# Graph attention with stacked scores: sixteen pairs written out for each engine instead of a loop over pairs of pairs

## The chip, the cores and the metric

The kernel runs on one core of a Trainium2 chip. A core has five engines, each with its own instruction stream: TensorE (PE in the profile, PEld for its weight loads), VectorE (DVE), ScalarE (ACT), GpSimd (POOL) and SyncE (SP), which here only issues DMAs. They meet through semaphores. The metric is the device time of one launch in microseconds; every time below is in microseconds unless marked ns.

## The reference

One graph attention layer with a residual and a layer norm, on 32 graphs of 256 nodes with 384 features, six heads of 64. All arithmetic is float32.

```python
q, k, v = (heads(x @ W + b) for W, b in ((Wq, bq), (Wk, bk), (Wv, bv)))
scores = einsum('bhqd,bhkd->bhqk', q, k) / sqrt(64)
probs = softmax(scores + where(adj, 0.0, -9e15)[:, None])
ctx = einsum('bhqk,bhkd->bhqd', probs, v)        # back to (32, 256, 384)
out = layernorm(x + (ctx @ Wf + bf))
```

`x` is (32, 256, 384), `adj` a boolean (32, 256, 256), the weights 384 by 384.

## The kernel before, in words

**Tiling.** The 32 graphs are worked as 16 pairs (`PAIRS`), two graphs of 256 tokens side by side, so a pair is 512 tokens wide. A product that needs float32 accuracy is made of three products of numbers split into a high and a low part (`split_product`, line 702). For the scores the low parts of q and k are stacked by DMA beside the high parts (`stack_heads`, lines 303 to 306), so that one matmul contracts over 128 rows.

**One pair.** A pair is worked in six units `u` (three groups of two heads, two graphs). Each unit makes scores (PE, line 720), adds the mask and takes a row minimum (DVE, line 569), takes exponentials and their sums (ACT, line 445), inverts the sums (DVE, line 577), scales the probabilities (POOL, line 373), turns them (PE, line 733), copies them out of PSUM (ACT, line 454) and multiplies by v (PE, line 750). Between these steps stand pieces of other pairs: transposes of x for the pair after next (line 762), the q, k and v projections of the next pair, the output projection of the pair before. The table `WORK` says which piece stands in which unit, and in which of eight PSUM banks it lands. `take` on ACT (lines 472, 482, 486) and on DVE (lines 608, 614, 624) empties these banks.

**What sets the order.** Everything is written by hand in program order, engine by engine. Each engine has a function `turn(i)` that writes one pair, and calls the helper `turns` (lines 133 to 141), which says how the pairs follow each other. Before, `turns` writes pairs 0 and 1 out, then a loop on that engine (`Fori`) of six rounds with two pairs in its body (pairs 2 to 13), then pairs 14 and 15. So the jump back to the top of the body is taken five times on each engine, once every two pairs; the sixth time the engine goes on behind the loop. Two pairs are in the body because buffers alternate by pair. Engines loop each on its own, with no common barrier. In the loop a semaphore's target depends on the loop register, so each such wait has register arithmetic ahead of it and, in the helper `hold` (lines 59 to 65), a `nop` behind it. In pairs written out the target is a constant, and `hold` is a plain wait.

**The way from one pair to the next.** The last steps on DVE in unit 5 are the low part of the context (line 581), the last `take` of x (line 608) and of the output projection (line 624). Then comes unit 0 of the next pair with the four masked score tiles (line 569). ACT's exponentials (line 445) wait for these, and ACT's and DVE's `take` of q (lines 482, 614) stand behind the first of them. PE waits for that `take` before it puts the next output projection in bank 0.

Of the kernel before, what the change touches and what calls it, by code (L numbers as in the profile page):

```python
# [67 lines left out]
def graph_attention(nc, x, adj, wq, bq, wk, bk, wv, bv, wf, bf, out):  # L68
# [7 lines left out]
    PAIRS = B // 2  # L76
# [55 lines left out]

    def turns(eng, turn):

        turn(Pair(0, 0))
        turn(Pair(0, 1))
        with eng.Fori(1, PAIRS // 2 - 1) as m:
            turn(Pair(m, 0))
            turn(Pair(m, 1))
        turn(Pair(0, PAIRS - 2))  # L140
        turn(Pair(0, PAIRS - 1))

    with ExitStack() as ctx:
        def sb(name, shape, dt):
# [134 lines left out]
        def _(sp):  # L279
# [63 lines left out]
            for n in range(4):  # L343
                sp.wait_ge(w_ready[n], 1)
            turns(sp, turn)
            last = Pair(0, PAIRS - 1)
            store(last.plus(-1))
# [9 lines left out]
        def _(pool):  # L357
# [67 lines left out]
            split_low(WV)  # L425
            pool.wait_ge(bias_loaded, 64)
            turns(pool, turn)
            last = Pair(0, PAIRS - 1)
            make_rstd(last.plus(-1))
# [4 lines left out]
        def _(act):  # L434
# [109 lines left out]
            copy_turned(first, 0)  # L544
            exps(first, 1)
            turns(act, turn)
            copy_turned(Pair(0, PAIRS - 1), UNITS - 1)
            for g in range(2):
# [363 lines left out]
```

## Time and profile before

| What | Time |
|---|---|
| median of 3 runs | 763.33 us (762.37 to 763.93) |
| the profiled execution | 762.24 us |
| its span, first to last instruction | 760.4 us |
| mean granted TensorE clock in it | 0.979 of full |

| Engine | busy, share of the span | instructions |
|---|---|---|
| PE | 714.1 us, 94% | 4512 |
| PE weight load | 619.1 us, 81% | 4512 |
| ACT | 444.8 us, 58% | 1222 |
| DVE | 391.5 us, 51% | 1316 |
| POOL | 288.3 us, 38% | 522 |

Register, branch and semaphore instructions are not counted as busy. The chain that ended last lies 80% on PE and 6% under "issue", which is time in which an engine waited for nothing that the profile shows. The queues called "instruction" in the list of DMA queues carry the engines' own code.

### The profile page before, as it was taken

Reading aid. Unit: us, or ns where it says so; the run is one execution under the profiler, and the core shown is the slowest. Engines: PE = TensorE matmul, PEld = TensorE weight load, DVE = VectorE, ACT = ScalarE, POOL = GpSimd, SP = SyncE. Lnnn points to the kernel's source line nnn. Section 1 sums busy time; section 2 is a strip of 40 time slices with the busy share of each in tenths; the row PEclk is TensorE's granted clock in tenths of the full one; section 3 lists DMA queues with packets and bytes.
Section 4 is the critical chain, followed back from the end, with each engine's and each line's share of the span. In section 5 each row is a group of like instructions: output and inputs, shape, how many; then the busy total and the mean of one; then the engine's idle time right before and its main releaser. Section 6 shows DMA issues by size and latency. Waiting matters only on the chain.

```text
span 760.4 us, 15425 instructions
## 1 busy us (share of the span) xinstructions
PE 714.1 (94%) x4512; PEld 619.1 (81%) x4512; DVE 391.5 (51%) x1316; ACT 444.8 (58%) x1222; POOL 288.3 (38%) x522
## 2 busy tenths in 40 slices
PE   5879999999979999799998999889997999999995
PEld 4768788888868888688887888778886888898884
DVE  3233545565535645455553555555454555555576
ACT  3446766666546655466555666456564575666662
POOL 1221343343423443253432533335332443434663
PEclk9989999999999999999998999999999999999998
DMA  7783857666645676547764476655756567467403
GB/s 224 166 214 86 199 139 179 162 174 159 174 118 141 178 175 165 124 121 201 178 176 117 104 199 168 175 125 134 187 142 175 125 155 189 119 159 179 128 15 112
DMA packets 66526, 117.11 MB, mean 154 GB/s; under 512 B 16656, under 2 KB 41872, under 8 KB 66448
## 3 DMA queue, kind: packets, MB, share of 16 engines
q1 hardware_dynamic: 66048, 115.77, 60.8%
q14 instruction: 64, 0.52, 0.2%
q10 hardware_dynamic: 400, 0.59, 0.2%
q8 instruction: 14, 0.23, 0.1%
HBM read 28.25 MB, written 12.58 MB: 54 GB/s over the span
## 4 chain that ended last, share of the span: by engine, by line
PE 80%; issue 6%; ACT 6%; DVE 3%; DMA 1%; POOL 1%; SPq 1%; DVEq 0%; ACTq 0%; POOLq 0%
PE proj_bank L702 46%; PE score_bank L720 11%; PE ctx_bank L750 10%; PE turned_bank L733 9%; ACT probs L445 3%; PE proj_bank L762 2%; DMA x_raw<-in_x_dram 1%; PE turned_bank L702 1%; ACT probs_t L454 1%; ACT ctx_high L458 1%; ACT xt_high L472 1%; DVE qk_flat L614 1%; DMA adj_raw<-in_adj_dram 1%; ACT qk_flat L482 1%; POOL probs L373 1%
## 5 line engine op out<-in xcount | busy, mean ns | idle before, releaser
L373 POOL TENSOR_SCALAR probs<-probs,inv_col 128x256 f32<-128x256 f32 x384 | 181.7, 491 | 413.8 <-DVE inv_col L577 413.6
L445 ACT ACTIVATE probs<-probs,low_col 128x256 f32<-128x256 f32 x384 | 192.1, 502 | 152.5 <-DVE low_col L569 152.5
L569 DVE CUSTOM_DVE_ANT_0 probs<-score_bank,mask 128x256 f32<-128x256 f32 x384 | 140.0, 420 | 58.3 <-PE score_bank L720 36.9
L720 PEld LDWEIGHTS score_bank<-qk_stack 128*128 128x128 f32 x768 | 103.6, 193 | 12.5 <-issue 12.2
L720 PE MATMUL score_bank<-qk_stack 128*128 128x256 f32 x768 | 112.2, 289 | 0.0
L454 ACT COPY probs_t<-turned_bank 128x512 f32<-128x512 f32 x192 | 101.3, 577 | 4.9 <-PE turned_bank L733 4.9
L733 PE MATMUL turned_bank<-ident,probs 128*128 128x128 f32 x768 | 101.3, 275 | 2.5 <-POOL probs L373 2.4
L733 PEld LDWEIGHTS turned_bank<-ident,probs 128*128 128x128 f32 x768 | 89.9, 141 | 10.4 <-POOL probs L373 3.6
L750 PE MATMUL ctx_bank<-probs_t,v_sb 128*64 128x256 f32 x760 | 92.6, 385 | 0.0
L702 PE MATMUL proj_bank<-xt_high,w_high 128*128 128x512 f32 x276 | 85.3, 418 | 2.9 <-DVE xt_low L608 1.2
L702 PE MATMUL proj_bank<-w_high,ctx_high 128*128 128x384 f32 x180 | 66.5, 370 | 22.0 <-DVE qk_flat L614 22.0
L581 DVE SCALAR_TENSOR_TENSOR ctx_low<-ctx_bank,bv_col,ctx_high 128x512 fp32r<-128x512 f32 x47 | 35.3, 751 | 88.0 <-ACT ctx_high L458 88.0
L702 PE MATMUL proj_bank<-xt_low,w_high 128*128 128x512 f32 x276 | 79.4, 397 | 0.0
L702 PE MATMUL proj_bank<-xt_high,w_low 128*128 128x512 f32 x276 | 78.4, 393 | 0.0
L445 ACT ACTIVATION_READ_ACCUMULATOR probs<-probs,low_col 128x1 f32 x384 | 72.4, 189 | 7.5 <-issue 7.5
L750 PEld LDWEIGHTS ctx_bank<-probs_t,v_sb 128*64 128x64 f32 x760 | 50.3, 136 | 30.9 <-issue 10.4
L614 DVE SCALAR_TENSOR_TENSOR qk_flat<-proj_bank,bq_col,qk_flat 128x512 fp32r<-128x512 f32 x46 | 34.6, 751 | 68.6 <-ACT qk_flat L482 68.6
L458 ACT ACTIVATE ctx_high<-ctx_bank,bv_col 128x512 fp32r<-128x512 f32 x47 | 32.4, 689 | 54.5 <-PE ctx_bank L750 54.5
L702 PE MATMUL proj_bank<-w_high,xt_high 128*128 128x384 f32 x186 | 63.9, 344 | 0.0
L702 PE MATMUL proj_bank<-w_high,ctx_low 128*128 128x384 f32 x180 | 63.5, 353 | 0.0
L702 PE MATMUL proj_bank<-w_low,ctx_high 128*128 128x384 f32 x180 | 63.3, 352 | 0.0
L702 PEld LDWEIGHTS proj_bank<-xt_low,w_high 128*128 128x128 f32 x276 | 53.0, 192 | 12.5
(100 smaller groups left out, 1002.2 us busy)
## 6 DMA issues: line engine op xcount, KB each, us to landing
qk_stack<-qk_flat SPq DMA_DIRECT2D x96, 384.0 KB, 4.3
qk_stack<-qk_flat SPq DMA_DIRECT2D x288, 128.0 KB, 3.8
x_raw<-in_x_dram SPq DMA_DIRECT2D x16, 768.0 KB, 4.8
out_dram<-y_sb SPq DMA_DIRECT2D x15, 768.0 KB, 3.7
resid<-in_x_dram SPq DMA_DIRECT2D x14, 768.0 KB, 4.6
adj_raw<-in_adj_dram SPq DMA_DIRECT2D x16, 128.0 KB, 4.7
out_dram<-y_sb SPq DMA_DIRECT2D x4, 192.0 KB, 1.9
y_sb<-in_L_gnn_Wq_dram ACTq DMA_DIRECT2D x1, 576.0 KB, 6.5
```

The source lines that it names most:

```text
L373: nc.gpsimd.tensor_scalar(tile, tile, inv_col[:, at:at + 1], 1.0, ALU.mult, ALU.mult).then_inc(scaled, 1)
L445: nc.scalar.activation(tile, tile, ACT.Exp, bias=low_col[:, at:at + 1], scale=-1.0, accum_out=sum_col[:, at:at + 1]).then_inc(exp_done, 1)
L454: nc.scalar.copy(probs_t[:, turned_slot(i, u), h], turned_bank[h][:]).then_inc(pt_ready, 1)
L458: nc.scalar.activation(ctx_high[:, i.par, c], ctx_bank[:], ACT.Identity, bias=bv_col[:, c:c + 1]).then_inc(ctx_high_ready, 1)
L569: nc.vector.tensor_tensor_reduce(out=probs[:, u % 2, k], in0=score_bank[(2 * u + h) % 3][:, q * S:(q + 1) * S], in1=mask[:, i.par, (u % 2) ...
L581: nc.vector.scalar_tensor_tensor(out=ctx_low[:, i.par, c], in0=ctx_bank[:], scalar=bv_col[:, c:c + 1], in1=ctx_high[:, i.par, c].bitcast(F ...
L614: nc.vector.scalar_tensor_tensor(out=qk_flat[:, slot, low], in0=proj_bank[bank][:], scalar=column[:, n:n + 1], in1=qk_flat[:, slot, high]. ...
L702: last = nc.tensor.matmul(bank_ap, stationary, moving, start=(n == 0), stop=(n == len(terms) - 1))
L720: mm = nc.tensor.matmul(banks[h][:, q * S:(q + 1) * S], qk_stack[:, c, h, 0, rows], qk_stack[:, c, h, part, keys], start=part == 1, stop=p ...
L733: mm = nc.tensor.transpose(turned_bank[h][:, at:at + P], probs[:, u % 2, h * QT + q, k * P:(k + 1) * P], ident[:])
L750: mm = nc.tensor.matmul(bank[d, g * S:(g + 1) * S], v_sb[:, i.par, g * QT + k, feats], probs_t[:, turned_slot(i, u), h, k * S:(k + 1) * S] ...
L762: mm = nc.tensor.transpose(full[:, t * P:(t + 1) * P], x_raw[:, j.par, t, tokens], ident[:])
```

## The change

`turns` now writes all sixteen pairs out, on every engine, with `turn(Pair(0, p))` for p from 0 to 15. Nothing else is edited. The tables, tiles, semaphores and the order of data instructions stay. The pairs 2 to 13 now take the branches for `isinstance(i.m, int)` in `turn`, which for these numbers write the same steps, with constant targets in the waits.

```diff
     def turns(eng, turn):
 
-        turn(Pair(0, 0))
-        turn(Pair(0, 1))
-        with eng.Fori(1, PAIRS // 2 - 1) as m:
-            turn(Pair(m, 0))
-            turn(Pair(m, 1))
-        turn(Pair(0, PAIRS - 2))
-        turn(Pair(0, PAIRS - 1))
+        for p in range(PAIRS):
+            turn(Pair(0, p))
```

The file is five lines shorter, so L564 after is L569 before. On DVE, at the end of the second pair of the loop's body, stands before:

```order
L577 RECIPROCAL inv_col<-sum_col 128x4
L580 REGISTER_ALU
L581 SCALAR_TENSOR_TENSOR ctx_low<-ctx_bank,bv_col,ctx_high 128x512
L607 REGISTER_ALU
L608 TENSOR_TENSOR xt_low<-proj_bank,xt_high 128x512
L622 REGISTER_ALU
L624 TENSOR_TENSOR y_sb<-proj_bank,resid 128x384
L137 REGISTER_ALU
L137 COMPARE_AND_BRANCH
```

and behind that branch either the top of the body or pair 14. At the end of each of these pairs DVE has after the change (here between pairs 3 and 4):

```order
L572 RECIPROCAL inv_col<-sum_col 128x4
L576 SCALAR_TENSOR_TENSOR ctx_low<-ctx_bank,bv_col,ctx_high 128x512
L603 TENSOR_TENSOR xt_low<-proj_bank,xt_high 128x512
L619 TENSOR_TENSOR y_sb<-proj_bank,resid 128x384
L564 ISA probs,low_col<-score_bank,mask 128x256
L564 ISA low_col 128x1
```

The data instructions stand in the same order. The register arithmetic and the branch are gone, and the next pair's first score tile follows directly. On ACT the end of the body reads before:

```order
L458 ACTIVATE ctx_high<-ctx_bank,bv_col 128x512
L471 REGISTER_ALU
L472 CAST xt_high<-proj_bank 128x512
L137 REGISTER_ALU
L137 COMPARE_AND_BRANCH
L445 ACTIVATE probs,sum_col<-probs,low_col 128x256 x3
L482 ACTIVATE qk_flat<-proj_bank,bq_col 128x512
```

where the last two rows are those of pair 14, behind the loop. What moved is the same as on DVE: only the register and branch instructions go. The code itself is longer: listed with runs of equal instructions merged, DVE's has 515 rows before and 1158 after, PE's 750 and 1713, ACT's 353 and 557.

## Rows read from the trace of the kernel before

**Rows 1.** The page, busy time by engine: us (share of the span) xinstructions.
```profile
PE 714.1 (94%) x4512; PEld 619.1 (81%) x4512; DVE 391.5 (51%) x1316; ACT 444.8 (58%) x1222; POOL 288.3 (38%) x522
```
**Rows 2.** The waits: engine, line <- releaser: us in total, times, longest.
```profile
PE proj_bank L702 <- DVE qk_flat L614: 22.6, 6, 4.7
DVE probs L569 <- issue: 21.4, 5, 4.4
...
ACT probs L445 <- issue: 7.5, 5, 1.7
```
**Rows 3.** The timeline at the first jump back: start, us, instruction, [idle before <-releaser].
```profile
206.58 0.55 DVE L624 TENSOR_TENSOR y_sb<-proj_bank,resid 128x384 f32<-128x384 f32 x1
...
211.50 0.42 DVE L569 CUSTOM_DVE_ANT_0 probs<-score_bank,mask 128x256 f32<-128x256 f32 x1 [4.37 <-issue]
...
214.22 0.20 ACT L445 ACTIVATION_READ_ACCUMULATOR probs<-probs,low_col 128x1 f32 x1 [1.75 <-issue]
...
216.02 0.75 DVE L614 SCALAR_TENSOR_TENSOR qk_flat<-proj_bank,bq_col,qk_flat 128x512 fp32r<-128x512 f32 x1 [3.05 <-ACT qk_flat L482]
...
216.82 0.45 PE L702 MATMUL proj_bank<-w_high,ctx_high 128*128 128x384 f32 x1 [4.74 <-DVE qk_flat L614]
```
**Rows 4.** The timeline of DVE between the body's two pairs, and at the loop's exit.
```profile
163.15 0.55 DVE L624 TENSOR_TENSOR y_sb<-proj_bank,resid 128x384 f32<-128x384 f32 x1
163.61 0.41 DVE L569 CUSTOM_DVE_ANT_0 probs<-score_bank,mask 128x256 f32<-128x256 f32 x1
...
672.62 0.55 DVE L624 TENSOR_TENSOR y_sb<-proj_bank,resid 128x384 f32<-128x384 f32 x1
673.08 0.41 DVE L569 CUSTOM_DVE_ANT_0 probs<-score_bank,mask 128x256 f32<-128x256 f32 x1
```
**Rows 5.** The chain in order of time, one and the same piece of work: start, us, what.
```profile
137.74 3.64 PE proj_bank L702 x18
...
231.14 3.64 PE proj_bank L702 x18
...
603.78 3.64 PE proj_bank L702 x18
...
690.64 3.64 PE proj_bank L702 x18
```
**Rows 6.** The chain, scores and output projection: undisturbed, then behind the jump.
```profile
170.23 0.96 PE score_bank L720 x8
171.19 1.57 PE proj_bank L702 x9
...
216.82 2.97 PE proj_bank L702 x9
219.79 1.36 PE score_bank L720 x8
```
**Rows 7.** Windows: stretch, us, busy (x) of PE, PEld, DVE, ACT, POOL, PEclk, DMA, GB/s.
```profile
110.00:206.00 96.00, 96.00 (x632) 83.72 (x631) 52.98 (x178) 61.38 (x169) 40.13 (x73) 1.00 0.65 161
...
217.40:219.90 2.50, 2.50 (x10) 2.50 (x9) 0.75 (x2) 0.62 (x2) 2.08 (x5) 0.50 0.00 0
```
**Rows 8.** DMA queues that carry code, whole span: packets, MB, share of 16 engines.
```profile
q14 instruction: 64, 0.52, 0.2%
...
q8 instruction: 14, 0.23, 0.1%
```
**Rows 9.** The same queues in the window 110 to 206.
```profile
q8 instruction: 5, 0.08, 0.3%
q14 instruction: 5, 0.04, 0.1%
```
**Rows 10.** The same in 206 to 213, around a jump back; q8 has no row there.
```profile
q14 instruction: 5, 0.04, 2.1%
```
**Rows 11.** The same in 300 to 393, one round of the loop; q8 has no row there.
```profile
q14 instruction: 10, 0.08, 0.3%
```

## The prediction, made before the changed kernel ran

> **What bounds the kernel now.** I read the busy times first. PE is busy for 714.1 of 760.4 us and nobody else for more than 58% [rows 1], so time can only come from PE's gaps or from a slower clock on it. There are about 46 us of gaps.
>
> Next the waits. Two rows stand out because they have no releaser and occur exactly five times: DVE before its first score tile (21.4 us in five, the longest 4.4) and ACT in its exponentials (7.5 us in five, the longest 1.7). PE's waits for DVE's `take` of q come to 22.6 us in six, the longest 4.7 [rows 2]. The loop jumps back five times.
>
> The timeline at the first jump shows how they hang together [rows 3]. DVE starts its last operation of the body at 206.58 (0.55 us), then nothing until 211.50: 4.37 us without a releaser, at the very place where the branch stands in its order. ACT loses another 1.75 us the same way behind its first exponential. So DVE's `take` of q comes only at 216.02, and PE, which had independent work until 212.08, about 5 us into DVE's gap, stands idle for 4.74 us until 216.82. The same sequence of DVE operations without a taken jump is in the trace twice as a control: between the two pairs of the body (163.15, then 163.61) and at the exit of the loop, where the branch is passed but not taken (672.62, then 673.08) [rows 4]. In both the score tile follows with no gap. So it is neither the pair boundary, nor the register arithmetic, nor the compare instruction: it is the jump.
>
> The queues that carry code say why. In 96 us of straight running, the first pass through the body among it, q14 carried 5 packets [rows 9]. In the 7 us around the first jump it carried 5 as well [rows 10], and 10 in each later round [rows 11]. Code that had just been executed is fetched again. q8 carried 5 packets in the straight part [rows 9] and none in the windows of later rounds; I read it as PE's queue, whose body stays resident, and PE has no gap of its own at the jump.
>
> The Trainium skill speaks of this on its page "Runtime: NRT & Kernel Launch", section "Instruction fetch mechanics": sequential code is fetched ahead while the current block runs, but a taken branch whose target is outside the two-block window has to wait for its block. The trace agrees on both halves (no gap at 163 and 673, 4.37 us at 206.58).
>
> **The change part by part.**
>
> *The five jumps go.* To price one I take the same piece of work (18 projection matmuls) at the same place in the body [rows 5]. From 603.78 to 690.64, two pairs with the exit and no jump, is 86.86 us. From 137.74 to 231.14, two pairs with a jump, is 93.40, so that jump costs 6.54. From 137.74 to 603.78 are five rounds with five jumps: 466.04 − 5 × 86.86 = 31.74 us, 6.35 each.
>
> The 6.54 is more than PE's 4.74 us of idling, and the rest is in the rows too. Behind the gap nine matmuls take 2.97 us where they take 1.57 undisturbed, and the scores 1.36 where they take 0.96 [rows 6]. That is 1.40 + 0.40 = 1.80, and 4.74 + 1.80 = 6.54. The granted clock in that stretch is 0.50, the lower level of 1.2 GHz, against 1.00 in the dense stretch before [rows 7]. Both parts go with the gap.
>
> *What is late next, once the jump is free?* Nothing on PE's path: between 110 and 206 PE is busy for 96.00 of 96.00 us at clock 1.00 [rows 7], and this stretch holds the same data instructions in the same order. Nor can the gain be larger than the stalls, since those 96 us have no gap left to close.
>
> *Register arithmetic and nops go.* On ACT and DVE they stand ahead of many waits. In the dense stretch they are all there and PE has no gap, so I take 0. The lower bound is no gain, since they cover no idle time of PE there; the upper is none either, as nothing is added. SP loses its nops also, and its DMAs keep their order; PE is dense with it as it is.
>
> *More code has to come in.* This is the only thing that the change adds. Ten pairs (434.3 us of work) that ran from code fetched again or resident become straight code. At the rate of the straight stretch, 5 packets of each queue in 96 us [rows 9], they need 434.3 × 5 / 96 = 23 on each. q8 would go from 14 packets [rows 8] to about 37; q14 loses five rounds of about 10 and gains 23, so from 64 to about 37. The lower bound of the cost is 0, which is what the straight stretch paid: PE 96.00 of 96.00 busy while 10 packets came in, with the DMA engines 65% busy. The upper bound for one late packet is a stall like the jump's, 6.35 us. I take 0, since the row that shows the very operation is the dense one, and keep one such stall in the range.
>
> *Head and tail* (up to 137.74, and from 690.64 on) keep their code.
>
> Sum: 762.24 − 31.74 = 730.50 us for the profiled execution, with a span of about 728.7. The median of the runs stands 1.09 us above that execution, so I predict 731.6 for the median.
>
> **The rivals.**
>
> *The stall is not the jump's.* It comes every second pair for a reason that survives, such as a buffer of the even pairs, and the change doesn't do what it says. Then the time stays at 763.3. For it: the profile gives no releaser, so the cause is inferred. Against it: the exit at 672.62 ends the same odd pair and has no gap [rows 4], and the packets of q14 gather at the jump [rows 10]. The same section of the skill's runtime page supports this rival by its sizes: it gives two blocks of 256 instructions to every engine but PE, and DVE's body, with about 220 of the 515 rows of its order, would lie inside. Then no fetch would be due, and the cause would be another one, with 763.3 as the result. But by rows 8 a packet of q14 is 0.52 MB / 64 = 8.1 KB, half of the page's block, and packets do come at the jump. The measurement decides. I give this rival 3%.
>
> *Straight code arrives late, and it becomes slower.* Place: PE. It goes through its code fastest, and from q8 it needs 23 further packets where in the loop it needed none. If its fetch-ahead slips when a packet falls into a burst of x, residual and stacking DMAs, PE itself stands still, in a stretch without slack. Price: a stall as at the jump, 6.35 us each, so all 23 late would give 23 × 6.35 − 31.7 = +114, about 878 us. It decides from the fifth late packet on (5 × 6.35 = 31.75 cancels the gain). For it: the DMA engines are already 65% busy [rows 7]. Against it: the 5 of q8 between 110 and 206 came while PE lost nothing [rows 7, 9]. 3%.
>
> *Now and then a packet is late.* One to four of them on DVE, ACT or PE cost 6.35 each: 738 to 757 us. DVE and ACT have slack between packets, so most late ones would be hidden. 6%.
>
> *Everything as computed*: 88%. Since the stalls go as a whole or not at all, its own width is only the scatter of the runs (1.6 us between the three) and some tenths for where PE's work falls: 730 to 734.
>
> **How the numbers follow.** Forecast 731.6. The range for 8 in 10 is 729.0 to 738.0: the forecast with its scatter, plus one late packet. Below 729 PE has no gap to give. A difference of under 0.2% (1.5 us) can't be told from none for this kernel. Faster: 88% + 6% = 94%. Same: the first rival, 3%. Slower: the second, 3%.
>
> **What would show it.** In the profile after: no wait of DVE before its score tiles with "issue" as releaser, and none of ACT; PE's wait for DVE's `take` of q down from 22.6 us to the one outside the loop; the distance between the same pieces of work 86.9 us for every two pairs from 137.74 on; PE's clock row at full in all slices between the head and the tail; q8 near 37 packets and q14 near 37; PE's busy time lower than 714.1 by about 9 us (five times 1.80) and its share up to about 97%. The forecast is wrong if the gaps of 4.4 us remain at every second pair (first rival), if new "issue" waits turn up on PE or spread over the pairs (the others), or if PE, now dense from 137.74 to about 659 (690.64 less 31.74) where a loop round broke its run every two pairs, is granted less than 1.00.

## The result, and the profile after

The changed kernel takes 729.77 us (median of 4 runs, 728.59 to 730.56) against 762.85 us in the same series. The ratio is 0.957, with a 95% interval of 0.9541 to 0.9598: 33 us less, 4.3%. The forecast was 731.6, with 729.0 to 738.0 as its range.

From the page of the profile after: busy time by engine, the granted TensorE clock in 40 slices (in tenths of full speed), and the code queues.

```profile
span 727.6 us, 13262 instructions
...
PE 703.4 (97%) x4512; PEld 610.6 (84%) x4512; DVE 389.6 (54%) x1316; ACT 445.5 (61%) x1222; POOL 290.4 (40%) x522
...
PEclk9989999999999999999999999999999999999999
...
q8 instruction: 36, 0.59, 0.3%
...
q14 instruction: 31, 0.25, 0.1%
```

The clock row of before had drops in the middle too:

```profile
PEclk9989999999999999999998999999999999999998
```

PE does the same 4512 matmuls in 703.4 us in place of 714.1 [rows 1]: the slow stretches behind the gaps are gone. PE's queue q8 carries 36 packets in place of 14, and q14, the queue of the others, 31 in place of 64 [rows 8].

The waits after, those that answer to rows 2 (engine, line <- releaser: us in total, times, longest). The rows with "issue" for DVE's score tile and ACT's exponentials no longer exist; these are left:

```profile
ACT probs L440 <- DVE low_col L564: 123.3, 95, 2.2
...
PE proj_bank L697 <- DVE qk_flat L609: 0.6, 1, 0.6
```

ACT's longest wait for DVE is 2.2 us; in the trace of before it was 6.2. PE's wait for DVE's `take` of q, 22.6 us in six before [rows 2], is down to 0.6 us, once. The timeline of DVE where the first jump was:

```profile
205.47 0.55 DVE L619 TENSOR_TENSOR y_sb<-proj_bank,resid 128x384 f32<-128x384 f32 x1
205.93 0.41 DVE L564 CUSTOM_DVE_ANT_0 probs<-score_bank,mask 128x256 f32<-128x256 f32 x1
...
208.80 0.75 DVE L609 SCALAR_TENSOR_TENSOR qk_flat<-proj_bank,bq_col,qk_flat 128x512 fp32r<-128x512 f32 x1 [1.41 <-ACT qk_flat L477]
```

The score tile follows at once, as it did in the controls [rows 4], and DVE takes q at 208.80 where it was 216.02 [rows 3]. A window over the whole middle (us, busy of PE, PEld, DVE, ACT, POOL, clock, DMA share, GB/s) and the piece of work of rows 5 in the chain:

```profile
81.00:660.00 579.00, 579.00 (x3758) 504.01 (x3757) 317.68 (x1084) 367.85 (x1021) 237.75 (x427) 1.00 0.66 166
```

```profile
136.63 3.64 PE proj_bank L697 x18
...
657.83 3.64 PE proj_bank L697 x18
```

PE is busy without a gap for 579 us at full clock. Between the two pieces lie 521.20 us, six rounds of 86.87, where [rows 5] show 690.64 − 137.74 = 552.90. That is 31.70 of the 32.87 us between the two profiled executions (762.24 and 729.37). The head is 1.11 us shorter (136.63 against 137.74), which the change doesn't touch, and the tail is the same (69.77 and 69.76). The head scatters by more than that: the same piece of work two places earlier in the chain, ahead of the first jump and of every loop's entry, starts between 106.69 and 109.28 in the fourteen traces of this document, with loops or without.

### The profile page after: what moved, and what is told of

The parts are those of the page before. It is cut to its first block, busy times and chain, and to the rows that moved or that the text cites. A ratio compares the mean times of both kernels' runs of the same rounds, so it can differ in the third digit from the quotient of the medians.

```text
span 727.6 us, 13262 instructions
## 1 busy us (share of the span) xinstructions
PE 703.4 (97%) x4512; PEld 610.6 (84%) x4512; DVE 389.6 (54%) x1316; ACT 445.5 (61%) x1222; POOL 290.4 (40%) x522
## 4 chain that ended last, share of the span: by engine, by line
PE 91%; ACT 3%; DVE 2%; DMA 2%; SPq 1%; POOL 1%; issue 1%; POOLq 0%; DVEq 0%
PE proj_bank L697 51%; PE score_bank L715 12%; PE ctx_bank L745 12%; PE turned_bank L728 11%; PE proj_bank L757 3%; ACT probs L440 1%; DMA x_raw<-in_x_dram 1%; PE turned_bank L697 1%; DMA adj_raw<-in_adj_dram 1%; DVE stats L626 1%; PE score_bank L855 0%; POOL probs L368 0%; ACT w_high L432 0%; SPq L300 0%; POOL w_low L373 0%
## 5 line engine op out<-in xcount | busy, mean ns | idle before, releaser
L368 POOL TENSOR_SCALAR probs<-probs,inv_col 128x256 f32<-128x256 f32 x384 | 183.7, 498 | 380.6 <-DVE inv_col L572 380.4
L564 DVE CUSTOM_DVE_ANT_0 probs<-score_bank,mask 128x256 f32<-128x256 f32 x384 | 139.4, 420 | 36.0 <-PE score_bank L715 36.0
L715 PEld LDWEIGHTS score_bank<-qk_stack 128*128 128x128 f32 x768 | 101.3, 189 | 12.4 <-issue 12.1
L715 PE MATMUL score_bank<-qk_stack 128*128 128x256 f32 x768 | 110.4, 286 | 0.0
L697 PE MATMUL proj_bank<-w_high,ctx_high 128*128 128x384 f32 x180 | 63.1, 351 | 0.0
L697 PE MATMUL proj_bank<-w_high,xt_low 128*128 128x384 f32 x186 | 62.7, 337 | 0.0
L697 PE MATMUL proj_bank<-w_low,xt_high 128*128 128x384 f32 x186 | 62.4, 336 | 0.0
```

The costliest lines, as they stand in the source:

```text
L368: nc.gpsimd.tensor_scalar(tile, tile, inv_col[:, at:at + 1], 1.0, ALU.mult, ALU.mult).then_inc(scaled, 1)
L564: nc.vector.tensor_tensor_reduce(out=probs[:, u % 2, k], in0=score_bank[(2 * u + h) % 3][:, q * S:(q + 1) * S], in1=mask[:, i.par, (u % 2) ...
L697: last = nc.tensor.matmul(bank_ap, stationary, moving, start=(n == 0), stop=(n == len(terms) - 1))
L715: mm = nc.tensor.matmul(banks[h][:, q * S:(q + 1) * S], qk_stack[:, c, h, 0, rows], qk_stack[:, c, h, part, keys], start=part == 1, stop=p ...
```

## The experiments

Each starts from the changed kernel. `turns` is also told its engine's name, and a constant `LOOPED` says on which engines the old loop stands again. Its body is that of before. The first four ask which engine's jump costs what. The kernel before, run again beside them in three series, took 761.97, 763.31 and 762.68 us, so that times of different series can be compared to about 1 us.

**The loop on DVE alone.**

```diff
+    LOOPED = ('dve',)
+
+    def turns(eng, turn, name):
+
+        if name not in LOOPED:
+            for p in range(PAIRS):
+                turn(Pair(0, p))
+            return
         turn(Pair(0, 0))
         turn(Pair(0, 1))
```

(Shown against the kernel before; the loop's lines follow unchanged.)

> The loop of six rounds stands on DVE alone; the other four engines have all sixteen pairs written out. Straight code takes 729.8 us, the loop on every engine 762.9. Theory (each engine fetches its own code again after its own jump, and DVE's and ACT's stalls add up on PE's path): the gap of about 4.4 us before DVE's first score tile comes back five times, ACT shows no stall of its own. After straight code DVE takes q 2.87 us after its first score tile (208.80 - 205.93), so with that tile at 211.50 PE would start again near 215.2 in place of 216.82: idle about 3.1 us in place of 4.74, and with the slow clock's 1.8 behind it 4.9 us a jump, 729.8 + 24.6 = 754. Rival A (DVE's jump alone makes the whole loss): 762. Rival B (ACT's fetch, which is hidden behind DVE's in the first trace, is what lasts longest): DVE's share is small, 740 to 750. Code packets of q14: 31 plus five times 2 to 4.

Measured 748.36 us (747.74 to 749.71): 18.6 more than straight code, some 6 less than the theory's 754 and inside rival B's band. q14 carried 49 packets, as expected. Timeline at the first jump, DVE and PE:

```profile
205.78 0.55 DVE L630 TENSOR_TENSOR y_sb<-proj_bank,resid 128x384 f32<-128x384 f32 x1
210.79 0.42 DVE L575 CUSTOM_DVE_ANT_0 probs<-score_bank,mask 128x256 f32<-128x256 f32 x1 [4.46 <-issue]
...
214.26 0.44 PE L708 MATMUL proj_bank<-w_high,ctx_high 128*128 128x384 f32 x1 [2.97 <-DVE qk_flat L620]
```

DVE's gap is the full 4.46 us, but ACT follows without a stall, so PE idles for 2.97 us in place of 4.74. At the five jumps it idles for 2.97, 3.02, 2.92, 2.33 and 2.95 us, near the 3.1 expected. What the expectation had wrong is the slow clock: it put 1.8 us of it behind every jump, and the clock fell only behind the second, third and fifth (last section). By the distance between equal pieces of work the five jumps cost 3.23, 4.80, 4.70, 2.57 and 4.73 us, in place of 4.9 each.

**The loop on ACT alone** (the same edit with `LOOPED = ('act',)`).

> The loop stands on ACT alone. In the trace of before ACT ends its last operation of the body at 205.75 and gets on only at 214.22, behind one exponential at 211.97 that waited for DVE. Theory as predicted (ACT adds 1.75 us to DVE's stall): without DVE's stall ACT's 1.75 is hidden, since PE has about 5 us of other work: 730 us, within 0.5%. Rival B (ACT's own fetch takes from 205.75 to 214.22, about 8.5 us, and alone suffices): PE stands still as long as before, 6.35 us a jump, 729.8 + 31.7 = 761.5 us, and the trace shows about 8 us of issue on ACT. Rival A (DVE alone matters): 730.

Measured 758.69 us (754.71 to 761.73), q14 at 50: 28.9 more. ACT's jump alone costs nearly all that the loop on every engine costs, and the expectation from the prediction's theory (730) failed. PE idles for 3.8 to 4.1 us at each jump, and the clock falls behind all five. Timeline at the first jump, ACT, then DVE:

```profile
204.68 0.59 ACT L478 CAST xt_high<-proj_bank 128x512 fp32r<-128x512 f32 x1
208.69 0.51 ACT L451 ACTIVATE probs<-probs,low_col 128x256 f32<-128x256 f32 x1 [3.41 <-DVE low_col L575]
212.83 0.20 ACT L451 ACTIVATION_READ_ACCUMULATOR probs<-probs,low_col 128x1 f32 x1 [3.63 <-issue]
...
206.90 0.08 DVE L575 DVE_READ_ACCUMULATOR2_ANT low_col<- 128x1 f32 x1
```

The first of ACT's waits is put down to DVE's `low_col`. But DVE had it at 206.98, 1.7 us before ACT started. So both of ACT's waits are read as waits for its code, one of 3.4 us and behind it one of 3.6, with a single exponential between them. In the trace of before the first hid behind DVE's gap, and only the second had a row.

**The loop on PE, SP and POOL.**

> The loop stands on PE, SP and POOL; DVE and ACT have their pairs written out. Theory (PE's body stays resident, and what POOL and SP lose is hidden): 729.8 us within 0.3%, q8 back to 14 packets from 36, q14 31 or fewer. Rival (a taken jump itself costs several us on any engine): PE has no slack, so five jumps at 4.4 us and more give 752 us or above.

Measured 730.13 us (728.69 to 730.86), q8 back at 14 packets, q14 at 27. These three loops cost nothing.

**Short jumps on DVE.** The compiler drops the nop, so the short loop consists of its counter and its branch.

```diff
             turn(Pair(0, p))
+            if name == 'dve' and 1 <= p < PAIRS - 2:
+                with eng.Fori(0, 2):
+                    eng.nop(nofuse=True)
```

> All sixteen pairs are written out, and on DVE a loop of two rounds with one nop in it stands behind each of the pairs 1 to 13: thirteen taken jumps on DVE, each to code that was just run. Theory (the cost is the fetch of code that is gone, not the jump): 729.8 us within 0.3%, no issue waits over 1 us. Rival (any taken jump empties the engine's code and costs 4.4 us): a gap of 4 us or more before the first score tile of thirteen pairs, over 780 us (729.8 + 13 x 4.9 = 793).

Measured 730.23 us (729.33 to 731.09), q14 at 31 packets. Thirteen taken jumps cost nothing. A jump costs only where it leads to code that is gone.

The two arrivals on ACT, with one instruction between them, suggested that the border of a piece of code lies just behind the top of the body.

**ACT's loop eight instructions later.**

```diff
         turn(Pair(0, 1))
+        for _ in range(8 if name == 'act' else 0):
+            eng.wait_ge(bias_loaded, 64)      # long fulfilled
+            eng.nop(nofuse=True)
         with eng.Fori(1, PAIRS // 2 - 1) as m:
```

> As the loop on ACT alone, with eight waits that are long fulfilled ahead of the loop, so that ACT's code lies eight instructions later. The loop on ACT alone took 758.7 us. Its trace shows two arrivals behind each jump: the first exponential at 208.69 (3.4 us after the last operation), its read of the accumulator at 212.83, another 3.6 us on: as if the border of a piece of code lay behind the first two instructions of the body. Theory (two fetches one behind the other, because of where the body's top lies in its piece): with the top moved over the border one fetch of about 3.4 us is left, ACT's 3.6 us of issue behind the exponential goes, DVE takes q near 211 and PE has other work until 211.6: 730 to 733 us. Rival (ACT's fetch takes 8 us whatever the place): 758.7 us as before. Packets of q14 about as before, 50.

Measured 729.01 us (728.22 to 730.33): eight idle instructions give back the whole 29 us. ("Fulfilled" or idle waits are waits whose semaphore reached its value long ago.) The time lies just under the expected band, and the reason given was wrong: not one of the two fetches went, but both. q14 carried 25 packets, fewer than straight code's 31 and half of the 50 before. Timeline of ACT at the jump:

```profile
204.12 0.59 ACT L481 CAST xt_high<-proj_bank 128x512 fp32r<-128x512 f32 x1
206.46 0.51 ACT L454 ACTIVATE probs<-probs,low_col 128x256 f32<-128x256 f32 x1 [1.75 <-DVE low_col L578]
206.88 0.19 ACT L454 ACTIVATION_READ_ACCUMULATOR probs<-probs,low_col 128x1 f32 x1
```

**All loops, ACT's eight instructions later.**

> The kernel before (loop on every engine) with the same eight fulfilled waits ahead of ACT's loop and nothing else. Theory: ACT's second fetch goes and DVE's single gap of 4.4 us sets the time, as with the loop on DVE alone: 748 us, within 2. Rival (with all engines fetching at once the places don't matter, or ACT's second fetch comes back behind DVE's): 762.

Measured 751.3 us (748.95 to 752.18), q14 at 40: DVE's gap sets the time (five "issue" waits, 22.9 us in all, the longest 4.8). That is 3 us above the expected 748 and outside its band of 2.

**POOL's body made longer**, by 60 and by 180 fulfilled waits at the end of the body.

> The loop stands on POOL alone and its body is made longer by 60 fulfilled waits, from 110 to 170 instructions in the built program. With loops on PE, SP and POOL q14 had 27 packets, so POOL's body of 110 was not fetched again. ACT's body (219 and 48 reads of an accumulator) and DVE's (293) were. Theory (a body stays as long as it fits in about two pieces of 8 KB): 170 still fits, q14 near 31 and 730 us. If a piece fetched ahead pushes the top out, the packets rise by about 4 per jump already here, to 50.

> The same with 180 waits, 290 instructions, about DVE's size. Theory: POOL's body is fetched again after each of five jumps, so q14 rises from about 31 by some 20 to 25, and POOL gets on about 4 us after the jump; POOL has slack there, 730 to 735 us. Rival (the length of the body has nothing to do with it): q14 near 31.

One run each: 728.84 us with q14 at 29, and 745.62 us with q14 at 30. The longer body is as long as DVE's and was not fetched again, so length alone doesn't decide, and the expectation of 20 to 25 more packets failed. Its 16 us more are the waits themselves: POOL stands still for about 9.9 us at the end of each of the six rounds, 55 ns for each of 180 (five rows under "issue" with 49.1 us, and one of 10.3 put down to DVE). From the results on the three engines (ACT 267 instructions, fetched again at one place and not eight later; POOL 290, not; DVE 293, fetched again) a new theory was made: pieces of 128 instructions, of which three stay. The lengths are those of the built programs. It was put to four tests.

**DVE's loop forty instructions later** (as above, with 40 waits for `'dve'`).

> As the loop on DVE alone (748.4 us, q14 49 packets), with 40 fulfilled waits ahead of DVE's loop. The eight waits on ACT took away not one of its two fetches but all (729.0 us, q14 25), and POOL's body of 290 instructions was not fetched again (q14 30). New theory: what counts is how many pieces of 8 KB, 128 instructions each by the packets' size and the counts, the body touches. Three pieces stay, four don't. Taking ACT's border (behind two instructions of the body) as a multiple of 128, DVE's body begins at about place 99 of a piece, and 99 + 293 = 392 is over 3 x 128 = 384: four pieces. Moved by 40 it begins at about place 11 and touches three: no fetch, no issue wait, 729.8 us within 0.3%, q14 near 25. Rival (DVE's body of 293 is too long wherever it lies, more than 256): 748 us, q14 near 49.

Measured 730.09 us (729.91 to 732.24), q14 at 25, no "issue" wait. As the theory had it.

**All loops, both shifted**: the kernel before with 48 idle waits.

> The kernel before, loop on every engine, with eight fulfilled waits ahead of ACT's loop and forty ahead of DVE's. New theory (no body touches more than three pieces): the whole loss of the loop goes, 729.8 us within 0.3%, with q8 at 14 packets and q14 at 64 - 49 = about 15 to 16. Rival (the length decides on DVE): 748 to 751 us.

Measured 731.87 us (730.41 to 732.46), ratio to before 0.9592 (0.9563 to 0.962), where straight code has 0.957. The code queues:

```profile
q8 instruction: 14, 0.23, 0.1%
...
q14 instruction: 15, 0.12, 0.0%
```

The loop's loss is gone with the loop in place, and 29 packets of code do what straight code does with 67. About 2 us above straight code are left. In its chain the first piece of the loop comes at 139.75 where it was 136.63 after the change, and from there all rounds are 86.87. Of these 3.12 us, 1.53 are there before the loop is entered (109.28 against 107.75), inside the scatter of the head. The other 1.59 are the price of the forty waits on DVE, paid once. The run with the loop on DVE alone and the same forty waits shows the same: 30.48 us between these two pieces, where straight code and ACT's eight waits alone have 28.88 and 28.87. DVE's score tile behind the waits comes late, and PE idles for it, 1.34 us in both runs. Here the run with the loop on DVE alone, at the loop's entry:

```profile
124.37 0.44 PE L711 MATMUL proj_bank<-w_high,ctx_high 128*128 128x384 f32 x1 [1.34 <-DVE qk_flat L623]
```

**POOL's long body moved by 90 instructions**, from three pieces to four.

> POOL's looped body of 290 instructions (with its 180 waits) again, which had 30 packets on q14 and took 745.6 us because of the waits' own time, now with 90 waits ahead of the loop, so that it begins at about place 103 of a piece: 103 + 290 = 393, four pieces. New theory: now it is fetched again at each of five jumps, q14 rises by 20 to 25 to about 50 to 55, and the time by 10 us or more, since POOL is already late at the jump. Rival (POOL keeps its code whatever the place): q14 30 or 31 and about 746 us.

One run: 775.19 us, q14 at 56 where it was 30. POOL has six "issue" waits, 81.2 us in all. The first jump and, last, the exit of the loop, where the 180 waits are passed and no jump is taken:

```profile
220.40 1.84 POOL L385 TENSOR_SCALAR probs<-probs,inv_col 128x256 f32<-128x256 f32 x4 [14.28 <-issue]
...
693.56 1.84 POOL L385 TENSOR_SCALAR probs<-probs,inv_col 128x256 f32<-128x256 f32 x4 [10.00 <-issue]
```

The same body at another place is fetched again: the five jumps show 14.2 to 14.3 us and the exit 10.0, so the jump adds 4.2 to 4.3.

**The eight waits behind ACT's loop** in place of ahead of it.

> The loop on ACT alone, with the eight fulfilled waits behind the loop in place of ahead of it, so that the place of its body is that of the first run (758.7 us). New theory (the place counts): 758.7 us within 0.4%, q14 about 50. Rival (the waits help by something else than the place): 729 us.

Measured 756.94 us (753.17 to 759.59), q14 at 50. The two waits are back, 3.49 and 3.60 us behind the first jump, and alike behind three more; behind the second jump they are 1.74 (no longer than without a loop) and 2.35 us, and PE idles there for only 0.89. It is the place that counts, not the waits.

## Why the prediction was right, point by point

- **The price of the five jumps** (31.74 us) held to 0.04 us. What carried it was the comparison inside one trace, the same piece of work with and without a jump, since it takes in whatever hangs on the jump, known or not. It holds for this one execution: its five jumps cost 6.5, 5.9, 7.1, 6.1 and 6.0 us, and other executions of the kernel before differ by the scatter of their jumps.
- **Idle time plus slow clock** (4.74 + 1.80): between 137.74 and 690.64 PE was busy for 530.88 of 552.90 us before, so 22.0 of the 31.7 us were idle time and 9.7 the slow clock, where 5 × 1.80 = 9 were expected. Its busy time over the whole span fell by 10.7 us. The clock is full through the middle.
- **The number for the median** was 1.8 us too high, and neither part of that is the change's: 1.1 us is the head, and 0.7 is what was added to get from the profiled execution to the median (1.09 us, where it was 0.40 after).
- **Nothing late next, nothing for the register arithmetic**: PE 579.00 of 579.00 us.
- **The code that comes in straight costs nothing**: held. q8 was forecast at 37 and had 36. q14 was forecast at 37 and had 31. The rate of 5 packets in 96 us was too coarse; the same window after the change has 4.
- **"It is the jump"** holds for the place and not for the cause. Thirteen other jumps were free, and so were the same five once the body lay elsewhere.
- **ACT's share was read wrongly.** The prediction put DVE's 4.37 us first and added 1.75 for ACT. Alone, DVE costs 18.6 us, ACT 28.9 and both together 33, not 47.5: the two run side by side, and the slower one, ACT with two fetches in a row, sets the end. Had only DVE's loop been written out, the gain would have been about 4 us of 33. The sum was right because it rested on no such split.
- **The first rival** (the stall is not the jump's) fell. What spoke for it were the sizes on the page "Runtime: NRT & Kernel Launch" of the Trainium skill, section "Instruction fetch mechanics", two blocks of 256 instructions. The prediction took DVE's body for about 220 rows that would lie inside them. In the built program it is 293 instructions, and whether two such blocks hold it depends on where it begins. Put a border of such blocks where ACT's two arrivals have one: then each of the three bodies that were fetched again would touch three blocks (ACT's, DVE's and POOL's moved one) and each that stayed would touch two. So the tests of the place fit the Trainium skill's two blocks of 256 as well as three pieces of 128. What speaks for the smaller pieces is the packets. On DVE the looped program (forty instructions later) and the straight one differ by 769 instructions and by 6 packets (25 against 31), so a packet is 128 instructions. And a jump brought five packets of q14 per engine (24 to 26 for five jumps: 49 against 25, 50 against 25, 40 against 15, 56 against 30), one more than the four pieces of the body, where three whole blocks would be six. No run separates the two readings by the time.
- **The second and third rivals** (late packets) didn't show: no "issue" wait on DVE or ACT, none above 1.5 us on PE's weight loads outside the first load of x.

## What to carry to other kernels

An "issue" gap that comes back once per round at the top of a loop was a fetch of code here. To tell, count the packets of the instruction queues around it. Price it by the distance between equal pieces of work with and without the jump, and don't trust the releaser named for an engine that stands behind another gap. The cure is to write the loop out. Where code must stay small, the place of the body is worth a trial: some idle instructions ahead of the loop did here what writing it out did, once 8, once 40 of them, and the 40 cost 1.6 us themselves.

## What the runs showed of the hardware

- On DVE, ACT and POOL a loop's body of 267 to 293 instructions stayed resident at one place in the code and was fetched again at every jump at another: ACT 267 instructions, 758.7 or 729.0 us, by 8 instructions; DVE 293, 748.4 or 730.1, by 40; POOL 290, q14 56 or 30, by 90. In pieces of 8 KB (128 instructions) those that stayed touch three and those that were fetched again touch four. The gap of a fetch was 3.4 to 4.8 us on DVE and for ACT's first exponential, and 4.2 to 4.3 on POOL. Where the borders lie was inferred from ACT's two arrivals, and the place then forecast the result right for DVE, twice, and for POOL. That the fourth piece is taken by code fetched ahead fits the five packets per jump, and no run tested it.
- PE's body stays (q8 14 packets) though it was never changed in size, so its limit isn't known.
- The length of an idle stretch alone doesn't say whether TensorE's clock falls behind it. With the loop on DVE alone PE idled for 2.97, 3.02, 2.92, 2.33 and 2.95 us at the five jumps. The clock stayed at 1.00 behind the first and the fourth and stood at about 0.50, the lower level of 1.2 GHz, behind the other three. With all loops and ACT's shifted, it stayed at 1.00 behind 3.17 us and fell behind 2.83. A jump with the slow clock cost 4.7 to 4.8 us in place of 2.6 to 3.2. Behind the first two jumps of the loop on DVE alone (columns as in [rows 7]):

```profile
214.50:217.00 2.50, 2.50 (x18) 2.50 (x18) 1.31 (x3) 0.95 (x2) 2.34 (x5) 1.00 0.03 7
304.90:307.40 2.50, 2.50 (x10) 2.50 (x9) 0.83 (x2) 0.69 (x2) 2.08 (x5) 0.51 0.00 0
```
